# One block from the third layer's vector update to the fourth layer's norm, in an eight-stage graph network on one core

**Profile.** The page is one execution under the profiler, slowest core; times in us unless marked ns, Lnnn a source line. Parts: engine busy times, 40 slices in busy tenths (PEclk is TensorE's granted clock), DMA queues, the critical chain, the costliest instruction groups (busy, mean ns, idle before and its releaser), DMA issues. The chain is left out here.

```text
span 2648.0 us, 23901 instructions
## 1 busy us (share of the span) xinstructions
PE 2085.0 (79%) x5190; PEld 892.6 (34%) x5190; DVE 1742.0 (66%) x4493; ACT 656.6 (25%) x1801; POOL 1562.5 (59%) x1563
## 2 busy tenths in 40 slices
PE   6986887877887879768999759485878777588975
PEld 3442223333433334334333224233222224233232
DVE  7765774588788887761176741526999992466853
ACT  3540001222222222220000010104777773010000
POOL 5774776677777777766677710004888870047720
PEclk9998999998989899998999979678999998799987
DMA  5556664499999999983277600005666640057711
GB/s 190 210 210 164 210 210 136 159 400 398 406 398 397 398 398 402 402 342 119 78 222 210 202 13 0 17 7 181 212 217 223 216 144 17 0 181 210 210 39 52
DMA packets 184319, 542.87 MB, mean 205 GB/s; under 512 B 47132, under 2 KB 49648, under 8 KB 179392
## 3 DMA queue, kind: packets, MB, share of 16 engines
q0 software_dynamic: 136080, 459.45, 48.9%
q1 hardware_dynamic: 48128, 82.20, 9.5%
HBM read 485.86 MB, written 55.69 MB: 205 GB/s over the span
## 5 line engine op out<-in xcount | busy, mean ns | idle before, releaser
L1563 POOL DMA_INDIRECT m0g_rows<-in_L_ffn_w_rows,m_memory x512 | 510.2, 997 | 167.4 <-issue 108.0
L1513 PE MATMUL m_out<-m0g_rows,m_diag 128*128 128x512 f32 x1024 | 494.3, 634 | 126.4 <-ACT m_diag L1463 126.3
L1657 DVE SCALAR_TENSOR_TENSOR m0g_rows<-XL,m0g_rows 128x512 f32<-128x512 f32 x512 | 336.0, 689 | 92.1 <-DMA m0g_rows<-in_L_ffn_w_rows,m_memory 89.5
L1513 PEld LDWEIGHTS m_out<-m0g_rows,m_diag 128*128 128x128 f32 x1024 | 198.6, 201 | 382.2 <-issue 205.1
L1463 ACT ACTIVATE m_diag<-ident,m_value 128x128 f32<-128x128 f32 x512 | 163.6, 390 | 493.8 <-DVE m_value L1663 493.8
L1856 PE MATMUL t_part<-t_mess,t_hot 128*128 128x512 f32 x288 | 159.4, 635 | 85.8 <-DVE t_mess L1901 68.4
L925 PE MATMUL l0a_part<-l0a_rows,l0a_hot 128*128 128x512 f32 x288 | 154.8, 634 | 48.0 <-DMA l0a_rows<-rows,l0a_at 42.9
L1795 POOL DMA_INDIRECT t_rows<-rows,t_at x144 | 165.2, 1147 | 29.6 <-issue 20.8
L1882 DVE TENSOR_TENSOR tg_total<-tg_total,t_part 128x1024 f32 x144 | 174.3, 1210 | 10.0 <-issue 6.9
L642 POOL DMA_INDIRECT by_dst<-loose_d,slot x136 | 133.2, 979 | 76.7 <-issue 40.2
L339 POOL DMA_INDIRECT by_src<-pre_ring,slot x136 | 133.9, 984 | 59.1 <-issue 39.6
(11 more groups left out here) (394 smaller groups left out, 3067.0 us busy)
## 6 DMA issues: line engine op xcount, KB each, us to landing
t_fil<-by_src SPq DMA_DIRECT2D x36, 1040.0 KB, 5.8
m0g_rows<-in_L_ffn_w_rows,m_memory POOLq DMA_INDIRECT x512, 6.3
rows<-l1t_row SPq DMA_DIRECT2D x32, 256.0 KB, 2.0
l1w_w<-in_L_gnn_W_rel SPq DMA_DIRECT2D x4, 1024.0 KB, 9.7
l1h_w<-in_L_gnn_W_ffn SPq DMA_DIRECT2D x2, 2048.0 KB, 7.3
l0a_rows<-rows,l0a_at POOLq DMA_INDIRECT x144, 3.6
l1a_rows<-rows,l1a_at POOLq DMA_INDIRECT x144, 3.7
t_rows<-rows,t_at POOLq DMA_INDIRECT x144, 4.0
```

The source lines that it names most:

```text
L1513: pe.matmul(out[u][:], diag[slot][:], rows[:, slot, D:2 * D], start=h == 0 and k == 0, stop=h == HEADS - 1 and k == TOPK - 1).then_inc(use ...
L1563: pool.indirect_dma_start(rows[:, slot, :], None, a["L0_ffn_w_rows"], bass.IndirectOffsetOnAxis(ap=memory[T % 2][:, h * TOPK + k:h * TOPK ...
L1657: last = dve.scalar_tensor_tensor(out=rows[:, first + k, 0:D], in0=c.XL[:, T, :], scalar=1.0, in1=rows[:, first + k, 0:D], op0=ALU.mult, o ...
```

**Old kernel.**

- time, median of 3 runs: 2650.22 us (2647.7 to 2653.13)
- profiled execution: its own time: 2649.74 us
- profiled execution: span of the trace: 2648.0 us
- busy share of the span: PE, DVE, ACT, POOL: 79%, 66%, 25%, 59%
- TensorE clock granted, mean: 0.925 of full speed
- last sum of the third layer's messages (DVE) starts: 2181.12 us in the span
- fourth layer's aggregation starts its first operation: 2340.97 us in the span

**Computes.**

```python
def _layernorm(x, eps=1e-05): return (x - mean(x)) / sqrt(var(x) + eps)       # x is 1024 x 512

# third graph part: agg holds the summed messages of a node, 128 channels of each kind
S = agg[:, :2 * F] @ (W1_s / sqrt(2 * F))
V = einsum('nmi,mc->nci', agg[:, 2 * F:8 * F].reshape(n, 2 * F, 3), W1_v) / sqrt(2 * F)
S = shifted_softplus(S) @ (W2_s / sqrt(C))
V = einsum('nci,cd->ndi', V, W2_v) / sqrt(C)
x = x + concatenate([S, V.reshape(n, 3 * C)], axis=1)

# third feed-forward part: each of 8 experts chooses its 64 tokens out of 1024
xf = _layernorm(x)
probs = softmax(xf @ Wr, axis=0)
vals, idx = top_k(probs.T, 64)
h = gelu(einsum('ecd,edf->ecf', xf[idx], W1) + b1[:, None, :])                # 32 hidden units for each expert
out_e = einsum('ecf,efd->ecd', h, W2) + b2[:, None, :]
x = x + zeros_like(x).at[idx.reshape(-1)].add((vals[..., None] * out_e).reshape(-1, 512))

# fourth graph part
feature = _layernorm(x)
neigh = segment_sum(feature[src], dst) / maximum(degs, 1)[:, None]
x = x + relu(concatenate([feature, neigh], -1) @ W + b)
```

**Change tried.** The third layer's update, the norm behind it, the choice of tokens, the experts and the fourth layer's norm become one block, `vector_tail`. Both norms go tile by tile: as soon as a tile of `X` has its last sum, its moments, root, centring and transposition follow. The exponential and logarithm of the softplus are issued between the copies of the first products. The copies of the turned sums are shared by ACT and DVE. The experts' first upper product and the scores of the first half of the tokens are issued among the last tiles, the second upper product ahead of the scores of the second half, and the remaining two upper products beside the choice. The gates are then spread over the hidden units into the PSUM buffers of the upper products. The experts' weights are loaded when the block starts, and those of the fourth layer once `total` is free. The choice itself has the same operations as before. The stage around it keeps `XLT` from the third layer's norm to the fourth layer's aggregation.

```diff
-def vector_update(nc, c, w1, w2, total):
+def vector_tail(nc, c, a, w1, w2, total, next_loads):
+    HALF, NE, CAP = NT // 2, 8, 64
     with Stage(nc, "t3") as s:
+        expert = Weights(s)
+        gate_w = expert.add("gate_w", [P, DC, NE], by_rows(a["L2_ffn_Wr"]))
+        e1 = expert.add("e1", [P, DC, 256], by_rows(a["L2_ffn_W1_t"]))
+        eb1 = expert.add("eb1", [P, 2], a["L2_ffn_b1_t"])
+        e2 = expert.add("e2", [P, 2, D], by_rows(a["L2_ffn_W2_t"]))
+        eb2 = expert.add("eb2", [NE, D], a["L2_ffn_b2"])
         sums_t = s.sb("sums_t", [P, 8, N])
         size = s.sb("size", [P, N])
         mid = s.sb("mid", [P, 4, N])
+        stats = s.sb("stats", [P, 2, NT, 6])
+        mv = s.sb("mv", [P, 2, NT, 2])
+        dev = s.sb("dev", [P, 2, NT])
+        rdev = s.sb("rdev", [P, 2, NT])
+        top = s.sb("top", [NE, 1])
+        sums = s.sb("sums", [NE, 1])
+        best = s.sb("best", [NE, CAP])
+        ehid, probs, left, gate_t = sums_t[:, 0:2, :], sums_t[0:NE, 2, :], sums_t[0:NE, 3, :], sums_t[0:NE, 4, :]
         turn = [s.ps(f"turn{k}") for k in range(2)]
-        first = [s.ps(f"first{k}") for k in range(2)]
-        second = [s.ps(f"second{k}") for k in range(2)]
-        w_ok, turned, taken, one, copied, sized, clipped, raised, logged, mid_ok, two, added, chain = (
-            s.sem(n) for n in ("w_ok", "turned", "taken", "one", "copied", "sized", "clipped", "raised",
-                               "logged", "mid_ok", "two", "added", "chain"))
+        pair = s.ps("pair", [P, 2 * D])
+        other = [s.ps(f"other{k}") for k in range(4)]
+        first = edown = [pair[:, 0:D], pair[:, D:2 * D]]
+        logits, second, eup = pair[0:NE, :], other[0:2], other
+        expert_in, next_in, chain = (s.sem(n) for n in ("expert_in", "next_in", "chain"))
+        w_ok, turned, taken_act, taken_dve, one, copied, sized, clipped, raised, logged, mid_ok, two = (
+            s.sem(n) for n in ("w_ok", "turned", "taken_act", "taken_dve", "one", "copied", "sized", "clipped",
+                               "raised", "logged", "mid_ok", "two"))
+        added, moment, rooted, centred, swapped, kept = (s.sem(n) for n in (
+            "added", "moment", "rooted", "centred", "swapped", "kept"))
+        scored, lowered, lifted, gates = (s.sem(n) for n in ("scored", "lowered", "lifted", "gates"))
+        eupped, eactive, widened, gated, edowned, stored = (s.sem(n) for n in (
+            "eupped", "eactive", "widened", "gated", "edowned", "stored"))
         kinds = [(0, 1)] + [(2 + i, 5 + i) for i in range(3)]
         scales = [(Y0 / 16, Y1 / math.sqrt(3.0) / 16), (Y1 / 16, Y0 / 16)]
         work = [(o, n) for o in range(4) for n in range(2)]
+        ework = [(h, n) for n in range(2) for h in range(2)]
+        by_kind = [slice(k * P, (k + 1) * P) for k in range(DC)]
         with nc.Block() as block:
+            @block.sync
+            def _(sp):
+                expert.start(sp, expert_in)
+                sp.wait_ge(turned, 2 * NT)
+                for there, source in next_loads:
+                    sp.dma_start(there, source).then_inc(next_in, 16)
+                for t in range(NT):
+                    sp.wait_ge(centred, NT + t + 1)
+                    sp.dma_start(c.rows[t * P:(t + 1) * P, :], c.XL[:, t, :]).then_inc(stored, 16)
+                expert.finish(sp, expert_in)
+                sp.wait_ge(next_in, 16 * len(next_loads))
+                sp.wait_ge(stored, 16 * NT)
             @block.tensor
             def _(pe):
+                def transposes(k, t):
+                    nth = k * NT + t
+                    pe.wait_ge(centred, nth + 1)
+                    if nth >= 2:
+                        pe.wait_ge(kept, nth - 1)
+                    for x in range(DC):
+                        last = pe.transpose(turn[t % 2][:, x * P:(x + 1) * P], c.XL[:, t, by_kind[x]], c.ident[:])
+                    last.then_inc(swapped, 1)
+                def gate_scores(n):
+                    for k in range(DC):
+                        last = pe.matmul(logits[:, n * D:(n + 1) * D], gate_w[:, k, :], c.XLT[:, k, n * D:(n + 1) * D],
+                                         start=k == 0, stop=k == DC - 1)
+                    last.then_inc(scored, 1)
+                def expert_hidden(i):
+                    h, n = ework[i]
+                    for k in range(DC):
+                        last = pe.matmul(eup[i][:], e1[:, k, h * P:(h + 1) * P], c.XLT[:, k, n * D:(n + 1) * D],
+                                         start=k == 0, stop=k == DC - 1)
+                    last.then_inc(eupped, 1)
                 for i in range(NT * 2):
                     if i >= 2:
-                        pe.wait_ge(taken, i - 1)
+                        pe.wait_ge((taken_act, taken_dve)[i % 2], i // 2)
                     for k in range(4):
                         col = (i % 2 * 4 + k) * P
                         last = pe.transpose(turn[i % 2][:, k * P:(k + 1) * P], total[:, i // 2, col:col + P], c.ident[:])
                     last.then_inc(turned, 1)
                 pe.wait_ge(w_ok, 6)
-                pe.wait_ge(taken, NT * 2)
+                pe.wait_ge(taken_act, NT)
+                pe.wait_ge(taken_dve, NT)
                 for i, (o, n) in enumerate(work):
                     if i >= 2:
                         pe.wait_ge(copied, i - 1)
                     for k in range(2):
-                        last = pe.matmul(first[i % 2][:], w1[:, min(o, 1), k, :],
+                        last = pe.matmul(first[i % 2], w1[:, min(o, 1), k, :],
                                          sums_t[:, kinds[o][k], n * D:(n + 1) * D], start=k == 0, stop=k == 1)
                     last.then_inc(one, 1)
                 pe.wait_ge(copied, len(work))
@@ -1946,31 +1957,113 @@
                         last = pe.matmul(second[t % 2][:, o * P:(o + 1) * P], mid[:, o, t * P:(t + 1) * P],
                                          w2[:, min(o, 1), :], start=True, stop=True)
                     last.then_inc(two, 1)
+                    if t >= 2:
+                        transposes(0, t - 2)
+                pe.wait_ge(expert_in, 16 * len(expert.loads))
+                pe.wait_ge(kept, HALF)
+                gate_scores(0)
+                transposes(0, NT - 2)
+                pe.wait_ge(added, 2 * NT)
+                expert_hidden(0)
+                transposes(0, NT - 1)
+                expert_hidden(1)
+                pe.wait_ge(kept, NT)
+                gate_scores(1)
+                expert_hidden(2)
+                expert_hidden(3)
+                pe.wait_ge(gates, 1)
+                for i, (h, n) in enumerate(ework):
+                    pe.wait_ge(eactive, i + 1)
+                    pe.matmul(eup[i][:], c.spread[:, h * P:(h + 1) * P], gate_t[:, n * D:(n + 1) * D],
+                              start=True, stop=True).then_inc(widened, 1)
+                for t in range(NT):
+                    pe.wait_ge(gated, 2 * (t // HALF + 1))
+                    if t >= 2:
+                        pe.wait_ge(added, 2 * NT + t - 1)
+                    for h in range(2):
+                        pe.matmul(edown[t % 2], ehid[:, h, t * P:(t + 1) * P], e2[:, h, :], start=h == 0, stop=False)
+                    pe.matmul(edown[t % 2], gate_t[:, t * P:(t + 1) * P], eb2[:], start=False, stop=True)\
+                        .then_inc(edowned, 1)
+                    if t >= 2:
+                        transposes(1, t - 2)
+                for t in range(NT - 2, NT):
+                    transposes(1, t)
             @block.scalar
             def _(act):
+                def take(k, t):
+                    act.wait_ge(swapped, k * NT + t + 1)
+                    act.copy(c.XLT[:, :, t * P:(t + 1) * P],
+                             turn[t % 2][:].rearrange("p (k n) -> p k n", k=DC)).then_inc(kept, 1)
+                def root(k, t):
+                    act.wait_ge(moment, k * NT + t + 1)
+                    act.activation(dev[:, k, t:t + 1], mv[:, k, t, 1:2], ACT.Sqrt, bias=c.eps[:]).then_inc(rooted, 1)
                 act.preload_act_table_set("natural_log_exp_and_others")
                 for o in range(2):
                     for k in range(2):
                         act.mul(w1[:, o, k, :], w1[:, o, k, :], scales[o][k]).then_inc(w_ok, 1)
                     act.mul(w2[:, o, :], w2[:, o, :], 1.0 / math.sqrt(P)).then_inc(w_ok, 1)
-                for i in range(NT * 2):
-                    act.wait_ge(turned, i + 1)
-                    act.copy(sums_t[:, i % 2 * 4:i % 2 * 4 + 4, i // 2 * P:(i // 2 + 1) * P],
-                             turn[i % 2][:].rearrange("p (k n) -> p k n", k=4)).then_inc(taken, 1)
+                for t in range(NT):
+                    act.wait_ge(turned, 2 * t + 1)
+                    act.copy(sums_t[:, 0:4, t * P:(t + 1) * P],
+                             turn[0][:].rearrange("p (k n) -> p k n", k=4)).then_inc(taken_act, 1)
                 for i, (o, n) in enumerate(work):
```

(123 more changed lines are left out.)

**Effect.** Change in run time: -1.0%.

| | before | after |
|---|---|---|
| time, median | 2650.43 us, 4 runs (2647.7 to 2653.13) | 2621.86 us, 4 runs (2620.64 to 2625.43) |
| ratio to before | | 0.9895, 95% interval 0.988 to 0.991 |
| profiled execution: its own time | 2649.74 us | 2620.64 us |
| span of its trace | 2648.0 us | 2618.9 us |
| TensorE clock granted, mean | 0.925 | 0.925 |

A forecast was written before the change was run, and what follows sets the result against it. The prediction took one chain of stages, one engine working while others wait, as the bound. Savings of 3.5, 2.5, 1, 17 and 5.5 us make 29.5 us together, giving 2620 us, 2609 to 2633 for eight cases in ten.

The forecast's parts named there:

- The softplus comes out of the chain: Between last copy of the first products and second products: exponential and logarithm done in gaps between copies, 3.5 us less.
- Update, norm and scores lose 2.5 us: From second products to the choice: DVE sets the pace, some 2.3 us a tile; 33.6 us become about 31.
- The choice keeps its 26.5 us, and its boundary saves 1 us: The choice of tokens: its time stays at 26.5 us, and its boundary saves 1 us.
- The spreads and their gating take 7 us: Between choice and lower products: 23.8 us of upper products shrink to four spreads and gating, about 7 us; 17 less.
- Lower products and norm lose 5.5 us: From first lower product to the fourth layer's aggregation: 40.2 us become 34.7, 5.5 less.
- The turns: Lower products: eight turns of about 3.65 us each, with the transposes between them.
- Tail and stage's end: After the eight turns of the lower products: 4 us of tail, then the stage's end, within 34.7 us in all.
- Sharing the copies of the turned sums: Copies of the turned sums, shared by ACT and DVE: may save one more microsecond.
- The strongest way to a slower kernel: Upper and lower products into the aggregation: short gaps keep PE's clock low, ending near 2657 us; slower given 0.03.

**Why the prediction was right, and the steps that missed.**

The time after is 2621.86 us; 2620 us had been forecast. The main cause of the 28.6 us is that engines which took turns in this stretch, stage by stage, now work beside each other in one block: 29.51 us of waiting left the chain from the first transposition to the fourth layer's aggregation, while PE's busy time in the whole program hardly changed (2085.0 us before, 2082.8 after). No single piece makes up the gain.

The largest piece is the place of PE's four upper products (the experts' first multiplication), which need the normed input but not the gates. Before, they stood between the choice of tokens and the lower products (the second multiplication): 23.81 us from the first spread of the gates to the first lower product became 7.12, 16.69 us less. But only two of the four left the chain. The other two now stand ahead of the scores and hold the choice back by 6.09 us, as a kernel with the scores ahead of all four showed (24.36 us from the second products to the choice, against 30.45). So the products give 10.60 us of the 29.51. Update, first norm and scores without those two products give 9.21 (33.57 to 24.36), lower products and second norm 6.02, the softplus 3.58, the way from the choice to the spreads 0.86, and turning the sums takes 0.76 back.

That the place of the products counts was shown by two kernels that differ in nothing else, on one chip: with all four behind the gates 2628.59 us, with all four beside the choice 2614.61 us, 14.0 us apart. The kernel before took 2651.93 us there, so with all four behind the gates 23.3 us were still gained. That the second norm's overlap counts was shown too: with that norm put behind the lower products in the same block, the kernel took 11.2 us more on the same chip. No run takes out the softplus or the first norm alone. Their 3.58 and 9.21 us are read from the traces, and how much of the 9.21 is due to the order by tiles and how much to the barriers that went away is not shown.

The windows of the changed kernel show what PE did (busy time by engine, granted clock in the column PEclk); the first is the stretch ahead of the choice, the second the choice, the third the spreads, the last two the lower products:

```profile
core 0: us, PE busy (x) PEld busy (x) DVE busy (x) ACT busy (x) POOL busy (x), PEclk, DMA share, GB/s
2213.00:2243.50 30.50, 26.60 (x129) 15.21 (x130) 16.65 (x49) 8.92 (x18) 0.00 (x0) 1.00 0.00 1
2243.50:2270.00 26.50, 7.02 (x17) 2.85 (x17) 24.56 (x30) 6.20 (x7) 0.00 (x0) 0.68 0.00 0
2270.00:2277.10 7.10, 7.10 (x9) 2.47 (x9) 2.06 (x3) 0.00 (x0) 0.00 (x0) 0.50 0.00 0
2277.10:2281.70 4.60, 4.60 (x7) 1.46 (x6) 0.69 (x1) 0.00 (x0) 0.00 (x0) 0.62 0.00 0
2281.80:2305.00 23.20, 23.20 (x67) 9.13 (x66) 14.53 (x34) 4.42 (x12) 0.00 (x0) 1.00 0.18 69
```

And the rows of its timeline ahead of the choice: the last tile's centring, its transposition, the second upper product, the copy that completes the normed input, the second scores:

```profile
2231.25 0.55 DVE L2060 TENSOR_SCALAR XL<-X,t_mv,t_rdev 128x512 f32<-128x512 f32 x1
...
2235.86 0.60 PE L1918 MATMUL t_turn<-ident,XL 128*128 128x128 f32 x4
...
2236.30 3.60 PE L1930 MATMUL t_other<-tg_xlt,t_e 128*128 128x512 f32 x8
...
2236.50 0.59 ACT L1996 COPY tg_xlt<-t_turn 128x512 f32<-128x512 f32 x1 [3.29 <-PE t_turn L1918]
...
2239.83 3.60 PE L1923 MATMUL t_pair<-tg_xlt,t_gate_w 128*8 128x512 f32 x8
```

- *The softplus comes out of the chain, 3.5 us.* Right: from the end of the last copy to the second products 3.62 us became 0.04. Exponential and logarithm fit into the waits of ACT between the copies.
- *Update, norm and scores lose 2.5 us; the vector engine sets the pace at 2.3 us a tile, and two upper products lie in PE's queue ahead of the scores.* Right in the sum (3.12 us), and DVE did set the pace, at 2.11 us a tile (additions starting at 2216.01 and 2218.12 us). The two products were counted in, but their place was taken as given. They held the choice back: with the scores ahead of them the choice started after 24.36 us instead of 30.45, and the kernel took 2614.61 us. PE takes its matmuls in the order of the program; the Trainium skill, "TensorE: Matmul & The Clock Gate", section "Step-by-step: what each phase is for", says that only weight loads are pulled ahead. The trace agrees: the second scores started at 2239.83 us, when the upper product ahead of them ended, although their last input had been copied by 2237.09 us; and the last tile, centred by 2231.80 us, was transposed at 2235.86, behind the first upper product.
- *The choice keeps its 26.5 us, and its boundary saves 1 us.* Right: 26.50 us, and DVE was busy for 24.56 of them; the boundary behind it, forecast at 1 us, gave 0.86.
- *The spreads and their gating take 7 us, since PE comes out of idleness.* Right: 7.12 us, at 0.50 of full speed, after 19.48 us of waiting.
- *Lower products and norm lose 5.5 us: eight turns of 3.65 us, 4 us of tail and the stage's end.* Right in the sum (6.02 us), partly by luck. The mechanism held: behind the last addition 9.68 us went, and ahead of it 3.66 came on. But two terms were off and in part cancel. The turns, 29.2 us together, took 27.49: five of them were 3.36 us (transpositions starting at 2287.69 and, five turns on, at 2304.47 us), the other three had no transposition in them, and the low clock lengthened the first to 4.77. Tail and stage's end, 5.5 us together, were 6.68. With the norm put back behind the lower products in the same block, the piece took 45.94 us against 34.07, longer than the 40.19 of the kernel before, and the kernel 2632.78 us against 2621.57 on the same chip. The overlap, not the barriers that went away, carries this piece.
- *Sharing the copies of the turned sums between ACT and DVE may add one microsecond.* Wrong: this piece became 0.76 us longer. With two buffers the copy of a buffer lies in that buffer's own cycle of turning, handing over, copying and handing back. With DVE's longer copy (0.69 us against ACT's 0.59) a pair of chunks took 1.44 us at full clock; ACT alone had done one in 1.32. With four buffers the copies that were shared did save time: 9.27 us instead of 15.34 for the sixteen chunks, 2613.83 us in one run.
- *The strongest way to a slower kernel: many short gaps keep PE's clock low.* It did not happen: the clock was 1.00 from 2213 to 2243.5 us, where PE was busy for 26.60 of 30.50 us, and 1.00 in the lower products from 2281.8 us on. Only the spreads and the first lower product ran at 0.50, after the 19.48 us of waiting, and from the start of the aggregation to the end the kernel lost 0.61 us.

**What to carry to other kernels.**

Work that needs only the input of a long chain on another engine can run beside that chain, and its whole time leaves the path; but in an engine's queue it belongs behind the last operation that the chain waits for. Here two of four products stood ahead of it, which cost 6 us. A norm after additions is worth doing tile by tile where another engine sets the pace of the additions; here that was worth 11.2 us. Before copies are shared between two engines, see whether the buffers or the copying engine set the pace: with two buffers, sharing saved nothing.

**What was not expected of the hardware.**

PE's clock does not always stay high while PE works. With the upper products behind the gates, PE had no gap from 2263.40 us on and had reached full speed, and yet the clock fell, and the lower products from 2284.80 to 2300.00 us ran at 0.50:

```profile
core 0: us, PE busy (x) PEld busy (x) DVE busy (x) ACT busy (x) POOL busy (x), PEclk, DMA share, GB/s
2270.00:2280.20 10.20, 10.20 (x25) 4.23 (x23) 0.00 (x0) 2.06 (x3) 0.00 (x0) 1.00 0.00 0
2280.30:2284.70 4.40, 4.40 (x9) 1.46 (x8) 2.07 (x3) 1.97 (x2) 0.00 (x0) 0.80 0.00 0
2284.80:2290.00 5.20, 5.20 (x6) 1.60 (x6) 0.69 (x1) 0.00 (x0) 0.00 (x0) 0.50 0.00 0
2290.00:2300.00 10.00, 10.00 (x12) 2.98 (x11) 3.65 (x8) 0.59 (x2) 0.00 (x0) 0.50 0.07 26
2300.00:2310.00 10.00, 10.00 (x30) 4.02 (x30) 6.27 (x15) 1.53 (x4) 0.00 (x0) 1.00 0.15 54
```

The clock fell in the course of the four spreads (matmuls with 8 rows, 4.54 us in all), which had followed the four upper products without a gap. The Trainium skill, "TensorE: Matmul & The Clock Gate", section "What's actually happening", gives two levels, 1.2 and 2.4 GHz, the lower one by default and after idleness. The trace agrees on the levels, 0.50 and 1.00 of full speed. But here PE fell to the lower one with no idleness ahead of it (busy for 10.20 of 10.20 us, then 4.40 of 4.40), and the measurement decides. That kernel's times also scatter most: 2634.66, 2630.83, 2626.36 and 2624.98 us, with mean granted clocks of 0.921, 0.923, 0.925 and 0.926; the profile is of the first.

The rise of the clock differs too. In the changed kernel it rose during the first lower product (its four matmuls took 3.69 us, and 3.59 in a second profile, those of the next 1.98). With the second norm put behind, the first two lower products ran low (3.78 us each; 3.78 and 3.70 in a second profile), though PE's instructions are the same up to there. Why the clock falls and rises as it does is left open.
